# Edge sort of a graph kernel: weights moved one stage behind the keys, old weights copied to PSUM

**Trace summary.** One profiled execution on the slowest core, in us unless ns is written; L12 is line 12 of the kernel. 1 busy time (PEld: TensorE's weight loads), 2 busy tenths in 40 slices (PEclk: granted clock), 3 DMA queues, 4 the chain that ended last, 5 costly groups with the idle time before them and its releaser, 6 DMA issues. The chain is left out here.

```text
span 7439.6 us, 103790 instructions
## 1 busy us (share of the span) xinstructions
PE 4279.5 (58%) x14839; PEld 3005.1 (40%) x14840; DVE 4093.2 (55%) x9543; ACT 2785.4 (37%) x8108; POOL 3613.3 (49%) x3740
## 2 busy tenths in 40 slices
PE   0343125556555655543997666666666666435998
PEld 0232113344334434432875444444444444333664
DVE  8999985455545445541335555555555555541225
ACT  4433223333333333321444444444444444512333
POOL 0000017777777777724025666666666666413005
PEclk9755557776777677766988666666666666557995
DMA  3000003333333333334223333333333333343114
GB/s 130 7 15 14 0 23 103 103 103 102 103 102 102 103 102 102 102 77 140 75 86 104 103 102 101 105 102 103 103 102 102 102 102 102 71 139 126 64 61 140
DMA packets 400254, 674.48 MB, mean 91 GB/s; under 512 B 82668, under 2 KB 276664, under 8 KB 400184
## 3 DMA queue, kind: packets, MB, share of 16 engines
q0 software_dynamic: 178560, 491.23, 23.8%
q1 hardware_dynamic: 204568, 161.00, 7.3%
q10 hardware_dynamic: 17056, 21.50, 0.9%
HBM read 571.80 MB, written 101.61 MB: 91 GB/s over the span
## 5 line engine op out<-in xcount | busy, mean ns | idle before, releaser
L757 POOL DMA_INDIRECT b_rows<-table,b_place x1664 | 1621.0, 974 | 1579.2 <-DVE b_place L769 1085.4
L1840 POOL DMA_INDIRECT g_rows<-table,g_place x1664 | 1606.8, 966 | 838.8 <-issue 430.5
L1980 PE MATMUL ps<-g_rows,g_spot 128*128 128x258 f32 x3328 | 1450.6, 596 | 889.7 <-DVE acc L1916 866.3
L845 PE MATMUL ps<-b_rows,b_spot 128*128 128x256 f32 x3328 | 1233.1, 535 | 913.9 <-ACT b_rows L830 907.4
L1980 PEld LDWEIGHTS ps<-g_rows,g_spot 128*128 128x128 f32 x3328 | 894.4, 291 | 1218.1 <-issue 1050.5
L845 PEld LDWEIGHTS ps<-b_rows,b_spot 128*128 128x128 f32 x3328 | 854.9, 271 | 1291.8 <-issue 1124.3
L830 ACT ACTIVATE b_rows<-b_rows,edge_w 128x256 f32<-128x256 f32 x1664 | 709.1, 496 | 1434.7 <-DMA b_rows<-table,b_place 1434.7
L790 DVE TENSOR_TENSOR X<-X,ps 128x256 f32 x1664 | 700.4, 421 | 774.9 <-PE ps L845 661.7
L1948 ACT ACTIVATE g_rows<-g_rows,g_e 128x129 f32<-128x129 f32 x3328 | 1021.2, 390 | 13.6
L1916 DVE TENSOR_TENSOR acc<-acc,ps 128x258 f32 x1664 | 705.1, 424 | 544.5 <-issue 224.8
L1537 POOL DMA_INDIRECT c_yr<-dram_made,c_pos_ring x196 | 190.9, 974 | 952.7 <-DVE c_pos_ring L1546 911.6
(11 more groups left out here) (242 smaller groups left out, 5114.8 us busy)
## 6 DMA issues: line engine op xcount, KB each, us to landing
e_xr<-dram_sent SPq DMA_DIRECT2D x218, 128.0 KB, 2.1
dram_made<-e_xr SPq DMA_DIRECT2D x218, 128.0 KB, 1.7
b_rows<-table,b_place POOLq DMA_INDIRECT x1664, 2.7
g_src_rows<-sorted_src SPq DMA_DIRECT2D x416, 64.0 KB, 2.9
g_rows<-table,g_place POOLq DMA_INDIRECT x1664
dram_sent<-zeros SPq DMA_DIRECT2D x1, 14592.0 KB
dram_xn<-r_xn SPq DMA_DIRECT2D x98, 128.0 KB, 1.7
e_xr<-dram_xn SPq DMA_DIRECT2D x98, 128.0 KB, 2.2
```

Source lines behind the costliest of these rows:

```text
L757: nc.gpsimd.indirect_dma_start(rows[:, q, k, :], None, dram["table0"][:, :], bass.IndirectOffsetOnAxis(place[:, q, k:k + 1], 0)).then_inc( ...
L845: nc.tensor.matmul(bank[q % 2 * QUAD + k][:, 0:D], spot[:, q, k, :], rows[:, q, k, :], start=True, stop=True).then_inc(summed, 1)
L1840: nc.gpsimd.indirect_dma_start(rows[:, q, k, :], None, dram["table1"][:, :], bass.IndirectOffsetOnAxis(place[:, q, k:k + 1], 0)).then_inc( ...
L1980: nc.tensor.matmul(bank[k][:, 0:2 * HW], spot[:, q, k, :], rows[:, q, k, 0:2 * HW], start=True, stop=True).then_inc(summed, 1)
```

**Starting point.**

| what | value |
|---|---|
| median of three runs | 7444.49 us |
| the profiled execution's own time | 7441.45 us |
| span of its trace | 7439.6 us |
| VectorE busy, 500 to 800 us | 284.95 of 300 us |
| ScalarE busy, 500 to 800 us | 99.05 of 300 us |
| TensorE busy, 500 to 800 us | 100.16 of 300 us |
| VectorE busy over the span | 4093.2 us (55%) |

**Computes.**

```python
x = x + gnn0(layernorm(x), edge_index, edge_weight, W)   # segment_sum(w[:, None] * (x W^T)[src], dst)
x = x + moe0(layernorm(x))
x = x + gnn1(layernorm(x), edge_index, W, b, a, 6250)    # attention over the same edges, two heads
x = x + moe1(layernorm(x))
```

**Change tried.** The weights of a stage are moved one stage later than its keys: VectorE first compares and sorts the keys of stage s and then moves the weights of stage s-1. The last stage of a round moves its own weights at once, behind those of the stage before. The marks are in SBUF, in two halves that alternate; before, most lay in PSUM. ScalarE copies both old halves of the weights to `turn_ps`, in the weights' own layout, and both moves read from there. In the last two stages of a round (`spare`), where `turn_ps` receives the turned keys, ScalarE copies only the low half, to a place of its own in PSUM, and the high move waits for the low one.

```diff
 class Totals:
+        ends = [s for s, st in enumerate(stages) if st.last]
+            spare = not st.first and (s in ends or s + 1 in ends)
-            saved += 0 if st.first else n
+            saved += 0 if st.first else n if spare else 2 * n
...
-        saved = sb("saved", [P, PAIRS], F32)
-        mark = sb("mark", [P, PAIRS], I32)
+        mark = sb("mark", [P, 2, PAIRS], I32)
-        mark_ps = ps[:, 4 * 512:4 * 512 + PAIRS].bitcast(I32)
+        spare_ps = ps[:, 4 * 512:4 * 512 + PAIRS]
...
             # VectorE (the old loop over the stages is replaced)
+                def sort_keys(s):
+                    st = stages[s]
                     if st.first:
                         dve.wait_ge(keys_in, turned_in[T.round[s]])
                     elif s > 0:
                         dve.wait_ge(keyed, T.keyed[s - 1])
+                        if st_alone(s - 1):
                             dve.wait_ge(alone, T.alone[s - 1])
+                    now, new = pairs_of(st, key_buf[holds[s]]), pairs_of(st, key_buf[(holds[s] + 1) % 3])
+                    if s >= 2:
+                        dve.wait_ge(moved, T.moved[s - 2])
+                    for (lo, hi), m in zip(now, packed(st, mark[:, s % 2, :])):
+                        nc.vector.tensor_tensor(m, lo, hi, ALU.is_gt).then_inc(marked, 1)
+                    for (lo, hi), (to_lo, _) in zip(now, new):
+                        nc.vector.tensor_tensor(to_lo, lo, hi, ALU.min).then_inc(keyed, 1)
+                    for (lo, hi), (_, to_hi) in zip(now, new):
+                        nc.vector.tensor_tensor(to_hi, lo, hi, ALU.max).then_inc(keyed, 1)
+
+                def move_weights(s):
+                    st = stages[s]
+                    marks = packed(st, mark[:, s % 2, :])
+                    dve.wait_ge(marked, T.marked[s])
+                    if st.first:
+                        dve.wait_ge(ws_in, len(BANKS) * T.round[s])
+                    else:
+                        dve.wait_ge(saved_ready, T.saved[s])
+                    into = pairs_of(st, w)
+                    if T.spare[s]:
+                        olds = [(lo, hi) for lo, (_, hi) in zip(packed(st, spare_ps), into)]
+                    else:
+                        olds = pairs_of(st, turn_ps)
+                    for (w_lo, _), (_, hi), m in zip(into, olds, marks):
+                        nc.vector.copy_predicated(w_lo, m, hi).then_inc(moved, 1)
+                    if T.spare[s]:
+                        dve.wait_ge(moved, T.moved[s] - len(marks))
+                    for (_, w_hi), (lo, _), m in zip(into, olds, marks):
+                        nc.vector.copy_predicated(w_hi, m, lo).then_inc(moved, 1)
+
+                for s, st in enumerate(stages):
+                    sort_keys(s)
+                    if s > 0 and not stages[s - 1].last:
+                        move_weights(s - 1)
                     if st.last:
+                        move_weights(s)
...
             # ScalarE, behind its wait for moved of stage s - 1
-                        for old, (w_lo, _) in zip(packed(st, saved), pairs_of(st, w)):
-                            nc.scalar.activation(old, w_lo, ACT.Copy).then_inc(saved_ready, 1)
+                        if T.spare[s]:
+                            for old, (w_lo, _) in zip(packed(st, spare_ps), pairs_of(st, w)):
+                                nc.scalar.activation(old, w_lo, ACT.Copy).then_inc(saved_ready, 1)
+                        else:
+                            for (_, old_hi), (_, w_hi) in zip(pairs_of(st, turn_ps), pairs_of(st, w)):
+                                nc.scalar.activation(old_hi, w_hi, ACT.Copy).then_inc(saved_ready, 1)
+                            for (old_lo, _), (w_lo, _) in zip(pairs_of(st, turn_ps), pairs_of(st, w)):
+                                nc.scalar.activation(old_lo, w_lo, ACT.Copy).then_inc(saved_ready, 1)
...
             # ScalarE, ahead of the evictions of the turned keys
+                            act.wait_ge(marked, T.marked[s - 1])
             # TensorE, ahead of the transposes of the keys
-                    if n > 0:
-                        pe.wait_ge(moved, T.moved[turns[n - 1] + 1])
+                    begin = turns[n - 1] + 1 if n > 0 else 0
+                    pe.wait_ge(moved, T.moved[max(begin, s - 2)])
```

More of the change, by code:

```diff
@@ L238, in __init__ @@
         self.keyed, self.marked, self.moved, self.saved, self.alone, self.round = [], [], [], [], [], []
+        self.spare = []
         keyed = moved = marked = saved = alone = rnd = 0
-        for st in stages:
+        ends = [s for s, st in enumerate(stages) if st.last]
+        for s, st in enumerate(stages):
             n = len(st.parts)
             rnd += st.first
+            spare = not st.first and (s in ends or s + 1 in ends)
+            self.spare.append(spare)
             keyed, marked, moved = keyed + 2 * n, marked + n, moved + 2 * n
-            saved += 0 if st.first else n
+            saved += 0 if st.first else n if spare else 2 * n
             alone += 0 if st.lone is None else 1
@@ L371, in sort_and_project, with st_alone @@
         sorted_at = at
+        def st_alone(s):
+            return stages[s].lone is not None
         def block_of(buf, g):
@@ L486, in _ @@
                 link(nc.vector.tensor_scalar(key_buf[0][:, :], key_buf[0][:, :], way[:, 0:1], None, ALU.mult))
[L488 to L492, removed]
+                dve.sem_inc(key_set, 1)
+                def sort_keys(s):
+                    st = stages[s]
                     if st.first:
@@ L496, in _ @@
                         dve.wait_ge(keyed, T.keyed[s - 1])
-                        if stages[s - 1].lone is not None:
+                        if st_alone(s - 1):
                             dve.wait_ge(alone, T.alone[s - 1])
[L500 to L531, removed]
-                    if st.last:
[L534 to L544, removed]
+                    now, new = pairs_of(st, key_buf[holds[s]]), pairs_of(st, key_buf[(holds[s] + 1) % 3])
@@ L545, in _ @@
+                for s, st in enumerate(stages):
+                    sort_keys(s)
+                    if s > 0 and not stages[s - 1].last:
+                        move_weights(s - 1)
+                    if st.last:
+                        move_weights(s)
                     if s == ROOT_AT:
@@ L617, in _ @@
                             act.wait_ge(edges_in, 16 * 9)
-                            act.wait_ge(key_set, 1)
-                        for old, (w_lo, _) in zip(packed(st, saved), pairs_of(st, w)):
-                            nc.scalar.activation(old, w_lo, ACT.Copy).then_inc(saved_ready, 1)
+                            act.wait_ge(key_set, 3)
+                        if T.spare[s]:
[6 more added lines that the diff above has]
+                                nc.scalar.activation(old_lo, w_lo, ACT.Copy).then_inc(saved_ready, 1)
                     if st.lone is not None:
```

**Effect.** The edit cost 0.64% of the run time.

The changed kernel takes 7491.56 us (median of four runs, 7485.37 to 7497.45) against 7443.88 us before: a ratio of 1.0064, 95% interval 1.0047 to 1.0082, or +48 us. The forecast was 7459 us with a range to 7475.

A forecast was written before the change was run, and what follows sets the result against it. VectorE was taken to bound the sort. About 29 us of waits go; copies between last moves add 26, late copies of partnerless keys 11 to 12 and 5; bubbles cancel: +14 us, 7459 us, range 7441 to 7475.

The forecast's parts named there:

- the last one: Whole kernel: the sort's summed waits, +14 us, taken as the kernel's whole change, giving 7459 us.
- VectorE's five passes a stage keep their length: Middle sort stages: five passes of about 0.93 us stay; moves at a round's start already take 1.03 us with these memories.
- the pause of 0.19 us a stage stays: Sort stages on VectorE: the bubble stays, since the compare of stage s waits for the moves of stage s-2 right ahead.
- The way to the other side: Sort: if waiting on older marks costs nothing, the 0.19 us of some 120 stages go, 23 us, giving 7436 us.
- the wait of a round's first move for the weights turned by TensorE goes: Round starts in the sort: 28.6 us in 21 waits vanish, about 29 us with lost overlap.
- a copy by ScalarE comes between the last two moves of a round: 22 last stages: ScalarE copies old values between two moves, 1.2 us each with handovers and lost overlap, +26 us.
- the keys without a partner, which only ScalarE copies, come late: Ten column stages: ScalarE's copy leaves VectorE waiting, +11 to 12 us in six stages, +5 in four starting a round.
- The sum for the sort: All sort terms together, gone waits against new ones: +14 us.

**Why the prediction missed.**

**The cause.** The changed kernel is 48 us slower by the medians and 51.8 us by the two profiled executions. Of these 51.8, 12.3 come from the sort and 36.6 from the loop of the attention gather, which the change does not touch. It gave VectorE 23 more instructions ahead of that loop. The loop's code moved against points 128 instructions apart at which VectorE issues late. Before, one such point fell on record 25 of the 132 that the trace has of a pass of the loop, ahead of a wait that lasted longer anyway: the wait record there is 0.26 us long where its likes have 0.36, so the late issue was hidden. After, the points fell on records 2 and 130, both in the open, 0.08 and 0.12 us late in each of some hundred passes. With 23 idle instructions (increments of a semaphore that nothing waits for) added to the old kernel and nothing else, the attention gather took 2460.6 us instead of 2424.8 and the kernel 7474.8 instead of 7445.7. With 105 added to the changed kernel, which makes 128, it took 2430.1 us and the kernel 7452.7, 7 us more than the old one, with the sort still 12.8 us longer.

**The step that failed** is the last one. The forecast summed the waits in the sort to +14 us and took that for the difference of the whole kernel, 7459 us. The loops behind the sort stood in it at nothing, without a reason; the attention gather alone gave +36.6 us. The sequencer's records of the kernel before do show the late point at record 25 of the attention loop, and the extra waits of the change can be counted; that such points lie 128 instructions apart came out only with the changed kernel's records. The range, 7441 to 7475, was that of the sort's terms alone.

**What held, in the sort.**
- That VectorE's five passes a stage keep their length, with the marks in SBUF and the old values in PSUM: 1.02 us a move, as before.
- That the pause of 0.19 us a stage stays, since a compare still stands right behind the moves it waits for: 1.12 us from start to start, before and after. (The prediction reads the pass that starts late as a move; in its rows it is the compare behind the high move.) The way to the other side (that this pause goes, 23 us) did not come.
- That the wait of a round's first move for the weights turned by TensorE goes (28.6 us), and that a copy by ScalarE comes between the last two moves of a round: +26 us forecast with lost overlap, 22.8 of waiting measured, in the 22 stages foretold.
- That the keys without a partner, which only ScalarE copies, come late: 16 to 17 us forecast, 11.6 + 6.8 = 18.4 measured. With that copy put ahead of the wait and of the weight copies, the sort fell from 988.9 to 978.2 us.
- The sum for the sort: +14 forecast, +12.3 measured. It is this close in part because two terms were off by about 2 and 3 us in opposite directions.

**What stays open.** The two late issues add 0.22 us to a pass on VectorE (0.12 at the last addition, 0.10 at the first pass behind the branch), but a pass grew by 36.6 / 102 = 0.36 us. Most of the rest is VectorE's wait for the gathered rows, which grew from 435.1 to 446.5 us over the loop. Why it grew is not shown. Part of it may be scatter: with the late point hidden as before (the changed kernel with 105 idle instructions, without and with the keys copied first) this wait was 441.9 and 437.1 us. With 8 idle instructions added to the changed kernel, one late issue stood in the open, and a pass grew by 0.14 us for 0.11.

The first gather has such a point too: with the change, and with the 23 idle instructions alone, record 4 of the 103 of its loop comes 0.10 us late (gap 0.149 us with the change, 0.046 before). Yet that gather grew only by 3.4 and 1.2 us, and not by the 10 us that a hundred passes would make. So a late point in the open need not cost its length in each pass; what took it up here was not tried.

**What to carry to other kernels.**

When a change lengthens an unrolled part, count the instructions that each engine gains and look at the tight loops behind it: here a loop of 132 instructions a pass, bounded by waits between engines, became 1.5% longer without a change in it. Compare the times stage by stage before explaining the total, and where an untouched stage moved, repeat the old kernel with as many idle instructions: eight of them took 20 us off the changed kernel, more than the 12 us by which its sort had grown. Work that another engine does beside the main order, as the copied keys here, should stand ahead of a wait that it does not need.

**What the runs showed of the hardware.**

In the loop of the attention gather VectorE issues late at points that lie 128 instructions apart in its program, in every pass: 0.08 us at the semaphore instruction behind the branch, 0.11 to 0.12 us ahead of an addition, 0.10 us ahead of a wait. In the loop of the first gather a copy came 0.10 us late. It isn't a load of code from memory in each pass: the traces have instruction packets of 8192 bytes in queue q14, and after the change none of them starts between 4090 and 6518 us, while the loop of the attention gather runs. These packets fit the distance: q14 shows 49 of them before and 50 after the change, which gives ScalarE 128 instructions more, and 51 where VectorE has 128 more as well. The Trainium skill ("Vector Engine (DVE) Microarchitecture Reference", the section on instruction fetch and dispatch) gives an instruction 64 bytes. By that, as an estimate, such a packet holds 128 instructions, the distance measured.

The Trainium skill ("Runtime: NRT & Kernel Launch", the section on instruction fetch mechanics) has an engine's instruction memory refilled in blocks of 16 KiB, 256 instructions, and the cost of a crossing mostly hidden. The traces have packets of 16384 bytes in queue q8 alone; in q14 they have 8192, and VectorE's late points lie 128 apart, so here the measurement decides. The late issue was hidden in the attention gather before, and in the open after the change at 0.08 to 0.12 us a point, with no packet fetched. What the sequencer does at such a point no run here shows.
